# Casts, folds and half of a rotation moved from VectorE to GpSimd, squares of phase 4 read by TensorE two steps later, narrower waits at phase 5

### What does this kernel compute?

```python
xn = _layernorm(x)                               # (4, 4096, 2048)
Bu_re = einsum('btd,nd->btn', xn, gamma * B_re)  # and Bu_im
h_t = A * h_{t-1} + Bu_t                         # complex; y = Re(C h) + D * xn
h1  = rmsnorm(xn, norm1_w)
h   = xn + (h1 @ wv + bv) @ wo
h2  = rmsnorm(h, norm2_w)                        # needs the mean of h*h over 2048
mlp = (silu(h2 @ w_gate) * (h2 @ w_up)) @ w_down # 5632 wide
g   = silu(where(routed, h + mlp, xn))
out = x + y * g
```

### What does the change do?

In `bu_pass` the casts go from VectorE to GpSimd, the loads of the second half wait for GpSimd's casts alone, and of the four multiplications that end the fold, two go to GpSimd. In `rotate`, one of the two groups goes to GpSimd with a scratch tile of its own. In phase 4 there are two tiles for the squares, and TensorE sums the squares of step d-2 after the 32 matmuls of step d. The fence ahead of phase 5 leaves out three more pairs of engines, and the first two weight loads wait for h2[0] instead.

```diff
@@ -461,26 +461,27 @@
     xbf_s = [arB(136 + 2 * i, TS) for i in range(2)]
 
     def bu_pass(src, mbc, rbc, mk_ps_free):
+        wait("sync", sG, sG.v)
         wait("sync", sV, sV.v)
         wait("tensor", sV, mk_ps_free)
-        mk_fold = None
+        mk_free = None
         for qp in range(2):
             c0 = qp * TS
             mkt = {}
-            mkv_cast = {}
+            mkg_cast = {}
             if qp == 1:
-                wait("sync", sV, sV.v)
+                wait("sync", sG, sG.v)
             for k in range(NK):
                 sl = k % 2
                 if k >= 2:
-                    wait("sync", sV, mkv_cast[k - 2])
+                    wait("sync", sG, mkg_cast[k - 2])
                 mk_x = dma("sync", sX[sl], xbh[sl],
                            src[k * 128:(k + 1) * 128, c0:c0 + TS])
-                wait("vector", sX[sl], mk_x)
+                wait("gpsimd", sX[sl], mk_x)
                 if k >= 2:
-                    wait("vector", sT, mkt[k - 2])
-                mkv_cast[k] = cp("vector", xbf_s[sl], xbh[sl], inc=sV)
-                wait("tensor", sV, mkv_cast[k])
+                    wait("gpsimd", sT, mkt[k - 2])
+                mkg_cast[k] = cp("gpsimd", xbf_s[sl], xbh[sl], inc=sG)
+                wait("tensor", sG, mkg_cast[k])
                 for pl in range(4):
                     for q in range(2):
                         mkt[k] = mm(ps[pl * 2 + q][:, :],
@@ -498,45 +499,61 @@
                     cp("vector", upl[di][:, cc:cc + 512], ps[pl * 2 + q][:, :])
             mk_free = milestone("vector")
             wait("tensor", sV, mk_free)
+            mk_stt = {}
             for di in range(4):
-                stt("vector", upl[di][:, c0:c0 + TS], mbc[:, c0:c0 + TS],
-                    smc(C_BS + di), upl[di][:, c0:c0 + TS], AL.mult, AL.add)
-                tt("vector", upl[di][:, c0:c0 + TS], upl[di][:, c0:c0 + TS],
+                mk_stt[di] = stt("vector", upl[di][:, c0:c0 + TS],
+                                 mbc[:, c0:c0 + TS], smc(C_BS + di),
+                                 upl[di][:, c0:c0 + TS], AL.mult, AL.add,
+                                 inc=sV)
+            for di in range(4):
+                eng = "vector" if di % 2 == 0 else "gpsimd"
+                if eng == "gpsimd":
+                    wait(eng, sV, mk_stt[di])
+                tt(eng, upl[di][:, c0:c0 + TS], upl[di][:, c0:c0 + TS],
                    rbc[:, c0:c0 + TS], AL.mult)
-            mk_fold = milestone("vector")
-        return mk_fold
-
-    def rotate(src, dst):
+        mk_v = milestone("vector")
+        mk_g = milestone("gpsimd")
+        return mk_free, mk_v, mk_g
+
+    pAT2 = arF(120, T)
+
+    def rotate(src, dst, mks=()):
         for g in range(NG):
+            eng = "vector" if g == 0 else "gpsimd"
+            for mk_s, mk_sem in mks:
+                wait(eng, mk_sem, mk_s)
+            scr = pAT if g == 0 else pAT2
             ur, ui = src[2 * g], src[2 * g + 1]
             cr, ci = dst[2 * g], dst[2 * g + 1]
-            tt("vector", pAT, ur, Rre[g], AL.mult)
-            tt("vector", cr, ui, Rim[g], AL.mult)
-            tt("vector", cr, pAT, cr, AL.subtract)
-            tt("vector", pAT, ur, Rim[g], AL.mult)
-            tt("vector", ci, ui, Rre[g], AL.mult)
-            tt("vector", ci, pAT, ci, AL.add)
+            tt(eng, scr, ur, Rre[g], AL.mult)
+            tt(eng, cr, ui, Rim[g], AL.mult)
+            tt(eng, cr, scr, cr, AL.subtract)
+            tt(eng, scr, ur, Rim[g], AL.mult)
+            tt(eng, ci, ui, Rre[g], AL.mult)
+            tt(eng, ci, scr, ci, AL.add)
 
     def scans(data, out, init_cols):
-        mk = None
+        mkv = None
         for g in range(NG):
             magc = smc(C_MAG + g)
             for ri in range(2):
                 i = 2 * g + ri
                 ini = init_cols[i] if init_cols else 0.0
-                mk = op("vector",
-                        lambda E, o=out[i], d1=data[i], mc=magc, iv=ini:
-                        E.tensor_tensor_scan(o, mc.broadcast_to([128, T]), d1,
-                                             iv, AL.mult, AL.add),
-                        inc=sV)
-        return mk
+                mkv = op("vector",
+                         lambda E, o=out[i], d1=data[i], mc=magc, iv=ini:
+                         E.tensor_tensor_scan(o, mc.broadcast_to([128, T]), d1,
+                                              iv, AL.mult, AL.add),
+                         inc=sV)
+        return mkv, mkv
 
     pmark("P0bu_nb")
-    wait("vector", sV, mk_bsum)
+    wait("gpsimd", sV, mk_bsum)
     mk_ps0 = milestone("vector")
-    bu_pass(xNB.ap(), mnb_bc, rnb_bc, mk_ps0)
-    rotate(upl, cpl)
-    scans(cpl, upl, None)
+    nb_free, nb_fv, nb_fg = bu_pass(xNB.ap(), mnb_bc, rnb_bc, mk_ps0)
+    rotate(upl, cpl, mks=((nb_fv, sV), (nb_fg, sG)))
+    mk_rotg = milestone("gpsimd")
+    wait("vector", sG, mk_rotg)
+    mk_snb_v, _ = scans(cpl, upl, None)
     for g in range(NG):
         a, b = Rre[g][:, T - 1:T], Rim[g][:, T - 1:T]
         c, d = Rre[g][:, 1:2], Rim[g][:, 1:2]
@@ -562,9 +579,11 @@
     milestone("vector")
 
     pmark("P0bu_own")
-    mk_ps1 = milestone("vector")
-    bu_pass(xT.ap(), m_bc, r_bc, mk_ps1)
-    rotate(upl, cpl)
+    mk_gin = milestone("vector")
+    ow_free, ow_fv, ow_fg = bu_pass(xT.ap(), m_bc, r_bc, nb_free)
+    rotate(upl, cpl, mks=((ow_fv, sV), (ow_fg, sG), (mk_gin, sV)))
+    mk_rotg2 = milestone("gpsimd")
+    wait("vector", sG, mk_rotg2)
     scans(cpl, upl, [smc(C_GI + i) for i in range(4)])
     for i in range(4):
         cp("vector", g_bf[:, i * T:(i + 1) * T], upl[i])
@@ -584,7 +603,7 @@
     xb3 = [arF(0, TS), arF(4, TS)]
     t3 = arF(8, TS)
     xb4 = arF(132, TS)
-    hsq4 = arB(140, TS)
+    hsq4 = [arB(140, TS), arB(138, TS)]
     t5 = [arF(136, 512), arF(138, 512)]
     rms2_bc = arF(128, TS)
     p6x = [arF(132, 512), arF(134, 512)]
@@ -654,6 +673,7 @@
         mk_grp = {}
         mk_hq = {}
         mk_stq = {}
+        mk_sq = {}
         mk_xc = {}
         for d in range(NK):
             slw = d % 2
@@ -687,16 +707,26 @@
                 mk_hq[2 * d + q] = tt("vector", h_pl[d][:, q * 512:(q + 1) * 512],
                                       h_pl[d][:, q * 512:(q + 1) * 512],
                                       ps[bank][:, :], AL.add, inc=sV)
+            if d >= 2:
+                dd = d - 2
+                wait("tensor", sS, mk_sq[dd])
+                for q in range(2):
+                    mk_stq[dd] = mm(ps[4 + q][0:1, :], ones_bf[:, :],
+                                    hsq4[dd % 2][:, q * 512:(q + 1) * 512],
+                                    dd == 0, dd == NK - 1,
+                                    inc=sT if q == 1 else None)
             wait("scalar", sV, mk_hq[2 * d + 1])
-            if d >= 1:
-                wait("scalar", sT, mk_stq[d - 1])
-            mk_sq = act(hsq4, h_pl[d], AF.Square, inc=sS)
-            wait("tensor", sS, mk_sq)
-            for q in range(2):
-                mk_stq[d] = mm(ps[4 + q][0:1, :], ones_bf[:, :],
-                               hsq4[:, q * 512:(q + 1) * 512],
-                               d == 0, d == NK - 1,
-                               inc=sT if q == 1 else None)
+            if d >= 2:
+                wait("scalar", sT, mk_stq[d - 2])
+            mk_sq[d] = act(hsq4[d % 2], h_pl[d], AF.Square, inc=sS)
+            if d == NK - 1:
+                for dd in (d - 1, d):
+                    wait("tensor", sS, mk_sq[dd])
+                    for q in range(2):
+                        mk_stq[dd] = mm(ps[4 + q][0:1, :], ones_bf[:, :],
+                                        hsq4[dd % 2][:, q * 512:(q + 1) * 512],
+                                        dd == 0, dd == NK - 1,
+                                        inc=sT if q == 1 else None)
         wait("vector", sT, mk_stq[NK - 1])
         cp("vector", rms2_bc[0:1, 0:512], ps[4][0:1, :])
         cp("vector", rms2_bc[0:1, 512:1024], ps[5][0:1, :])
@@ -717,7 +747,7 @@
             wait("vector", sT, mk1)
             ps_rd[bank] = cp("vector", rms2_bc[:, q * 512:(q + 1) * 512],
                              ps[bank][:, :], inc=sV)
-        milestone("vector")
+        mk_psfree4 = milestone("vector")
         h2tmp = [xb4, arF(136, TS)]
         mk_h2 = {}
         mk_tt = {}
@@ -734,10 +764,12 @@
                            scale=vp[:, 32 + d:32 + d + 1], inc=sS)
             wait("sync", sV, mk_tt[d])
             dma("sync", sO, hsp[d * 128:(d + 1) * 128, c0:c0 + TS], h_pl[d])
-        return mk_h2, sO.v
-
-    def phase5(s, mk_h2):
-        fence(skip=(("tensor", "scalar"),))
+        return mk_h2, sO.v, mk_psfree4, mk_tt[0]
+
+    def phase5(s, mk_h2, mk_psfree4, mk_h2tt):
+        fence(skip=(("tensor", "scalar"), ("tensor", "vector"),
+                    ("gpsimd", "scalar"), ("gpsimd", "vector")))
+        wait("tensor", sV, mk_psfree4)
         mk_wu = {}
         mk_grp = {}
         mk_ff = {}
@@ -746,6 +778,9 @@
```

(7 more changed lines are left out.)

### Where does the old version spend its time?

The page is one execution under the profiler, slowest core; times in us unless marked ns, Lnnn a source line. Parts: engine busy times, 40 slices in busy tenths (PEclk is TensorE's granted clock), DMA queues, the critical chain, the costliest instruction groups (busy, mean ns, idle before and its releaser), DMA issues.

```text
span 3906.2 us, 31639 instructions; the slowest of 8 cores (3849.9 to 3906.2 us)
## 1 busy us (share of the span) xinstructions
PE 2805.5 (72%) x11800; PEld 1177.4 (30%) x11800; DVE 1156.5 (30%) x1487; ACT 381.9 (10%) x458; POOL 446.0 (11%) x343
## 2 busy tenths in 40 slices
PE   0625433309773999999678781977399999968887
PEld 0101111104221444444333330422144444423333
DVE  5372455550234001100333333023300011033434
ACT  0203000011002000000000002100200000000000
POOL 0000000041000111111000004100011111100100
PEclk6856776759876999999898895987699999979888
DMA  2404332346555777777686864755477777776776
GB/s 44 151 22 151 86 86 86 86 97 68 84 83 117 70 76 76 76 77 77 89 122 95 120 96 108 70 86 86 108 76 76 76 76 76 76 98 104 107 110 98
DMA packets 735784, 348.15 MB, mean 89 GB/s; under 512 B 683394, under 2 KB 685458, under 8 KB 731538
## 3 DMA queue, kind: packets, MB, share of 16 engines
q0 software_dynamic: 679728, 178.28, 46.6%
q1 hardware_dynamic: 55906, 167.86, 13.8%
HBM read 490.79 MB, written 33.55 MB: 134 GB/s over the span
## 4 chain that ended last, share of the span: by engine, by line
PE 57%; DMA 20%; DVE 12%; issue 4%; ACT 2%; PEld 1%; POOLq 1%; PEldq 1%; DVEq 1%; POOL 1%; SPq 0%; ACTq 0%
PE ps L150 57%; DMA arena<-down_p 9%; DVE arena L154 5%; DMA arena<-xT 4%; DMA arena<-xNB 3%; DVE arena L174 2%; ACT arena L171 2%; DMA arena<-wv_p 2%; PEld ps L150 1%; POOLq L118 1%; DVE arena L158 1%; DMA arena<-up_p 1%; DVE arena L529 1%; PEldq L184 1%; DVE arena L166 1%
## 5 line engine op out<-in xcount | busy, mean ns | idle before, releaser
L150 PE MATMUL ps<-arena 128*128 128x512 bf16 x11264 | 2597.9, 394 | 716.2 <-DMA arena<-wv_p 225.3
L150 PEld LDWEIGHTS ps<-arena 128*128 128x128 bf16 x11264 | 1127.3, 101 | 2195.3 <-issue 983.7
L154 DVE TENSOR_TENSOR arena<-arena,ps 128x512 bf16<-128x512 f32 (+1 forms) x304 | 209.0, 688 | 1423.2 <-ACT arena L171 1125.4
L154 DVE TENSOR_TENSOR arena<-arena,m_bc 128x512 f32<-128x512 f32 (+1 forms) x112 | 123.8, 1105 | 815.8 <-PE ps L150 480.6
L171 ACT ACTIVATE arena<-arena 128x512 f32<-128x512 f32 (+4 forms) x135 | 146.8, 1088 | 1595.5 <-DVE arena L178 902.7
L150 PE MATMUL ps<-arena,ones_bf 128*1 128x512 bf16 x256 | 96.5, 507 | 223.6 <-ACT arena L171 194.9
L154 DVE TENSOR_TENSOR arena<-arena 128x512 f32<-128x512 f32 (+8 forms) x243 | 224.2, 923 | 34.4 <-DMA hspill<-arena 13.0
L144 POOL DMA_DIRECT2D arena<-gate_p x88 | 100.8, 1145 | 1147.4 <-PE ps L150 994.0
L171 ACT ACTIVATE arena<-ps 128x512 f32<-128x512 f32 x176 | 105.1, 597 | 1095.5 <-PE ps L150 1082.9
L144 POOL DMA_DIRECT2D arena<-down_p x64 | 85.9, 1344 | 789.9 <-PE ps L150 789.9
L174 DVE CAST arena<-arena 128x1024 bf16<-128x1024 f32 (+1 forms) x96 | 83.7, 872 | 271.0 <-DMA arena<-xT 132.8
(11 more groups left out here) (55 smaller groups left out, 478.2 us busy)
## 6 DMA issues: line engine op xcount, KB each, us to landing
arena<-xT SPq DMA_DIRECT2D x96, 512.0 KB, 5.1
arena<-gate_p POOLq DMA_DIRECT2D x88, 512.0 KB, 7.2
arena<-up_p POOLq DMA_DIRECT2D x88, 512.0 KB, 8.9
arena<-down_p POOLq DMA_DIRECT2D x64, 704.0 KB, 9.7
arena<-xT SPq DMA_DIRECT2D x16, 1024.0 KB, 5.8
arena<-xNB SPq DMA_DIRECT2D x16, 1024.0 KB, 5.7
arena<-xNB SPq DMA_DIRECT2D x32, 512.0 KB, 4.8
arena<-wv_p POOLq DMA_DIRECT2D x32, 512.0 KB, 6.3
```

What stands on the lines that cost most here:

```text
L150: E.matmul(o, l, r, start=a, stop=b), inc=inc)
L154: E.tensor_tensor(o, a, b, al), inc=inc)
```

### How fast was the old version?

| | |
|---|---|
| time before, two runs | 3882.85 and 4306.74 us |
| the profiled execution's own time | 3907.79 us |
| its span, slowest core (core 5) | 3906.2 us |
| TensorE busy | 72% of the span |
| VectorE, ScalarE, GpSimd busy | 30%, 10%, 11% |
| chain that ended last | TensorE 57%, DMA 20%, VectorE 12% |
| load of 512 KB of wv_p, issue to landing | 6.3 us (median) |
| granted TensorE clock, cores | 0.847 to 0.858 |
| bu_pass, rotate and scans, both halves of the sequence | about 422 to 805 us of the span |
| phase 4 | about 990 to 1235 us, and about 2545 to 2800 us |

### Did it help?

Faster: a run takes 3.1% less time than it did.

The changed kernel takes 0.9687 of the time of the kernel before, with a 95% interval from 0.9659 to 0.9714: about 3,770 us (3762.6 to 3778.7 in five executions) against about 3,893 us. The profiled execution after took 3770.1 us, its slowest core (core 4) 3768.5 us, against 3906.2 us.

A forecast was written before the change was run, and what follows sets the result against it. The prediction took TensorE's stop for the square in phase 4's ring as the bound: 140 us gained, less 20 for casts and 6 for rotation, plus 10 for earlier loads, about 120 us off 3,895: 3775 us, between 3710 and 3850.

The forecast's parts named there:

- the stop of 3.01 us: Phase 4: TensorE stands 3.01 us for the square in each step; this goes, and with it the matmuls slowed behind it.
- The step of phase 4: Phase 4: a step falls from 12.7 to 8.3 us, 4.4 us in each of 32 steps, 140 us.
- the wait for weights: Phase 4: weights through two buffers, 6.3 us a load in phase 3, now and then add to 7.07 us plus about 0.5 us.
- The stop and the clock: Phase 4: taken together as a 12.7 us step against 7.07 us for phase 3's 32 matmuls without that stop.
- The rotation: In `rotate`: two engines gain nothing; six operations at about 5 us equal twelve at 2.29, plus a few us, 6 in the sum.
- The folds: In `bu_pass`: sharing the fold's multiplications with GpSimd breaks even.
- The casts: In `bu_pass`: 64 casts at 1.3 us on GpSimd against 0.69 us on VectorE, half the difference paid, 20 us lost.
- the earlier loads of the second halves: In `bu_pass`: loading each second half earlier saves some 10 us in all.
- the forecast's strongest way to the other side: Casts cost as much as GpSimd's products, 53 us more; weights hold phase 4 at 11 us a step: 3,900 us, no gain.
- The waits at phase 5: Ahead of phase 5: narrower waits change nothing, since its first weights still wait for the last h2.

### Why was the prediction right, and which of its terms were off?

**The main cause.** The gain is that TensorE no longer stands still in each step of phase 4. With the two tiles for the squares and the later sums alone, the kernel took 0.959 of the time before, about 25 us less than the whole change (by the median span of all its cores 3735 against 3754 us, 19 us less); with all the rest of the change and without this part it took 1.0057. The forecast of 3775 us, in a range of 3710 to 3850 us, met 3,770 us for the reason given: the stop of 3.01 us went, and with it the slower matmuls behind it. That the sum came within 5 us is luck in part: phase 4 gave 12 us more than forecast, and the rotation cost 16 us more.

**The step of phase 4.** Forecast was a step of 8.3 us in place of 12.7 us, 140 us over 32 steps. The loops of the two sub-blocks went from 199 and 199 to 124 and 122 us, so from 12.4 to 7.7 us a step, 152 us in all. What was over-priced was the wait for weights. In the list of waits of the first loop (engine and line waited for: us in total, times, longest) it stands with three:

```profile
PE ps L150 <- DMA arena<-wo_p: 11.4, 3, 10.9
```

The longest, 10.9 us, is the wait for the first weights, which the kernel before had as well (11.3 us); the other two make 0.5 us. Although the loop moves 1.6 times as many bytes in a second (125 against 79 GB/s), two weight buffers keep up with a step of 7.7 us.

**The stop and the clock are two terms.** The forecast took them as one, from the difference of the measured steps, and was right to count both. With 13 unneeded matmuls put into each stop and everything else as before, the loop took 170 us at a granted clock of 0.99 in place of 199 us at 0.81. So about 29 of the 76 us of a sub-block were the clock alone. The other 47 us are in the main the stops, 15 of which lie between the first and the last of the loop's 16 groups of matmuls (waits of TensorE in the kernel before, from 990 to 1204 us):

```profile
PE ps L150 <- ACT arena L171: 45.9, 15, 3.5
```

The granted clock in one step of the kernel before, and in two steps after (busy time by window: us, busy time and instructions of each engine, PEclk, DMA share, GB/s):

```profile
1053.50:1058.00 4.50, 4.50 (x12) 1.56 (x11) 0.08 (x1) 0.00 (x0) 0.00 (x0) 0.50 1.20 206
1058.50:1062.80 4.30, 4.30 (x21) 1.76 (x18) 0.00 (x0) 0.00 (x0) 0.00 (x0) 1.00 0.00 0
```

```profile
1041.60:1048.60 7.00, 7.00 (x33) 3.02 (x34) 3.71 (x4) 1.06 (x1) 1.14 (x1) 1.00 1.00 159
1049.10:1056.10 7.00, 7.00 (x33) 3.04 (x32) 3.53 (x4) 1.06 (x1) 1.14 (x1) 1.00 0.97 142
```

After the stop the engine ran at 0.50, the level of 1.2 GHz, and did 12 matmuls in 4.5 us; then it rose to 1.00, 2.4 GHz, and did 21 in 4.3 us. Not every stop shows this: the second step of the loop, from 1015.70 to 1023.30 us, ran at 1.00. In the changed kernel, where these stops are gone, it is 1.00 in both steps shown and from 1042 to 1148 us as a whole. The Trainium skill, "TensorE: Matmul & The Clock Gate", section "Why this matters for your kernels", advises against idle gaps between bursts of matmuls, since the engine falls back to the lower clock. The filled stop agrees: it took away the gap alone, and the clock went from 0.81 to 0.99.

**The rotation was the mis-sized term.** Forecast was that six operations of about 5 us on each engine are as long as twelve of 2.29 us on VectorE, plus a few us: two engines were rightly seen to bring nothing, but the six took 6.46 us each, so that a rotation lasted 39.2 us and not 28.4 us, 22 us for the two where 6 us were forecast. The 5 us are twice 2.54 us, the mean of eight subtractions of half the size beside which GpSimd worked for a part of the time only: they took from 1.2 to 3.2 us, and twice the longest is what the rotation's operations took. In the rotation GpSimd is busy all the time, and a pair of operations takes about what the two take one after the other: 2.29 us on VectorE and twice 2.34 us on GpSimd, an estimate from its product of half the size, are 7.0 us; 6.5 us were measured. Added by itself to the kernel with the squares alone, the split cost 30 us at the end, 23 us by the median over all cores; with it taken out of the whole change, the first weights of phase 3 came 24 us earlier. The Trainium skill, "SBUF — State Buffer", section "SBUF: two separate sides", calls the port pair that VectorE and GpSimd share an exclusive lock, against a VectorE operation with two inputs in SBUF, and not a split of bandwidth. The trace agrees in the main, its 6.46 us being near the two one after the other. It shows such a wait by itself in the first fold after the change (timeline: start us, us, engine line op, count), where GpSimd's first product begins during VectorE's four scale-and-add operations:

```profile
476.93 7.33 DVE L166 SCALAR_TENSOR_TENSOR arena<-arena,small 128x1024 f32<-128x1024 f32 x4
479.82 3.36 POOL L154 TENSOR_TENSOR arena<-arena 128x1024 f32<-128x1024 f32 x1 [11.19 <-DVE arena L166]
```

The last of the four, from the chain of waits (start, us, what):

```profile
481.07 3.20 DVE arena L166
```

It takes 3.20 us where one takes 1.28 us: it ends at 484.27 us, about 1.1 us after GpSimd's product (479.82 + 3.36 = 483.18 us), so it seems to have stood until then. The folds, which were forecast to break even, took 11.9 us in place of 10.6 us here.

**The casts were over-priced up to phase 3.** Estimated were 1.3 us for a cast on GpSimd and 20 us lost, less 10 us for the earlier loads of the second halves. A cast took 1.07 us against 0.69 us on VectorE. With the rotation on VectorE, the casts and folds on GpSimd brought the first weights of phase 3 at 863.3 us in one execution, and at 858.4 us on four cores of another, where the kernel before had 859.2 us: 4 us or nothing, where 10 us had been forecast. At the end it is less clear: by the median over all cores that kernel is 8 to 15 us longer than the one with the squares alone (3743 and 3750 against 3735 us), so the 10 us may be right there. The chunks follow each other every 3.08 us after the change, as ten casts in a row with their starts from 505.51 to 533.22 us show, and every 3.00 us before it (506.93 to 533.97 us): most of a longer cast is hidden. In the forecast's strongest way to the other side, where a cast costs as much as a product, the 53 us are all that the casts would lose, 64 x 1.65 / 2, and not 53 us on top of the 20 us.

**The waits at phase 5** were forecast to bring nothing, and next to nothing was found: in the chain the last spill of h and the load of the first weights stand ahead of phase 5 as they did, and TensorE waits for these weights for 89 us in both sub-blocks, where it waited 91 us before. They were not run by themselves.

**Not settled** is what the whole change would gain with the rotation back on VectorE. Three executions took 3762 to 3773 us, like the whole change, though the work up to phase 3 was 24 us shorter; by the median over all cores it was 4 us shorter in one lot and 11 us in the other, and the kernel before differed by 8 us between lots. In one profile 19 us went into longer waits for the weights of phases 5 and 6, and why is open.

### What carries over to other kernels?

A short stop of TensorE in every step can cost more than itself, as the matmuls behind it ran at the lower clock here (29 of 76 us): price the step by the difference between a stopped and an unstopped loop, and let a result that another engine must finish be used one or two steps later. Splitting two-input elementwise work over VectorE and GpSimd at the same time can be slower than VectorE alone, so measure a pair of them side by side before halving a chain. GpSimd took the casts at almost no delay while VectorE stood still; where both worked at once, in the rotation, 22 us were lost.

### What was not expected?

VectorE's two-input operation became 2.8 times as long beside GpSimd (6.46 against 2.29 us), so that twelve operations took 28.4 us on one engine and 39.2 us on two.

Thirteen matmuls that nobody needs, in every step of phase 4, made the kernel 1.5% faster (0.9855).
